# A graph network's first layer: degrees from a sum of one-hots made by GpSimd

### What does this kernel compute?

```python
def _L0_gnn_ref(x, edge_index, lin_w, lin_b, linl_w, linl_b, linr_w, ln_g, ln_b):
    n = x.shape[0]
    src, dst = (edge_index[0], edge_index[1])
    cnt = segment_sum(ones_like(dst), dst, num_segments=n)
    cnt = maximum(cnt, 1.0)[:, None]
    for i in range(3):
        xp = relu(x @ lin_w[i].T + lin_b[i])
        msg = xp[src]
        agg = segment_sum(msg, dst, num_segments=n) / cnt
        h = agg @ linl_w[i].T + linl_b[i] + x @ linr_w[i].T
        if i != 2:
            h = layernorm(relu(h), ln_g[i], ln_b[i])
        x = h
    return x
```

### What does the change do?

GpSimd adds the one-hots of a step's first 16 gathered chunks, group by group, into three tiles (`hot_sum`); TensorE multiplies these three by the column of ones once per step and counts only the 17th chunk, and those beyond it, singly. VectorE adds the two counts. ScalarE and GpSimd get waits for each other on the one-hots' buffers. In the same change: `make_further` compares with an expression in place of a shifted column made ahead; the root product and its copy move behind the sum in some steps; and the first instruction of VectorE's loop of the first layer is loaded at a given slot (150) of a block of code.

```diff
+        HEAD = 150
-                with nc.Fori(0, (b - a) // 2, engines=[eng.engine], hint_back_edge=True) as i:
+                placed_at = {eng.engine: HEAD} if l == 0 and eng.engine == nc.vector.engine else None
+                with nc.Fori(0, (b - a) // 2, engines=[eng.engine], hint_back_edge=True, head_slot=placed_at) as i:
...
+            def held_before(self, j):
+                return (self, j - GG) if j >= GG else (self.prev, j + GN - GG)
...
+            def add_hots(s, j):
+                at, n = s.slot(j * GJ), len(range(j * GJ, min((j + 1) * GJ, GP - 1)))
+                of = hot_sum[:, s.odd, 0:n * P]
+                hots = hotg[:, at:at + n, :].rearrange("p s n -> p (s n)")
+                if j == 0:
+                    pool.wait_ge(near_counted, s.window + 1)
+                    pool.sem_inc(passed, 1)
+                    pool.tensor_copy(of, hots).then_inc(near_added, 1)
+                else:
+                    pool.wait_ge(near_added, s.group(j) + GG)
+                    pool.sem_inc(passed, 1)
+                    pool.tensor_tensor(of, of, hots, ALU.add).then_inc(near_added, 1)
...
                     pool.wait_ge(near_used, s.group(j) + 1)
                     pool.sem_inc(passed, 1)
+                    before, k = s.held_before(j)
+                    if before.lit:
+                        add_hots(before, k)
...
-                if s.layer == 0:
+                if count:
                     last = mm(sums[s.par][:, s.w:s.w + 1], hot_of, ones[:, 0:1], False, False)
...
-                    last = sum_rows(s, rows3[:, s.slot(i), :], hotg[:, s.slot(i), :])
+                    last = sum_rows(s, rows3[:, s.slot(i), :], hotg[:, s.slot(i), :],
+                                    s.layer == 0 and (i == GP - 1 or not s.lit))
...
                 pe.wait_ge(averaged, s.ended(LEAD))
+                if s.lit:
+                    pe.wait_ge(near_added, s.group(GN) + GG)
+                    for i in range(GJ):
+                        last = mm(ps_degree, hot_sum[:, s.odd, i * P:(i + 1) * P], ones[:, 0:1], i == 0, i == GJ - 1)
+                    last.then_inc(near_counted, 1)
...
-                        if not s.first and t == ROOT_AT:
-                            take_root(s)
...
+                if not s.makes:
+                    take_root(s)
...
                 act.wait_ge(near_used, s.group(j) + 1)
+                act.wait_ge(near_added, s.group(j) + 1)
...
-                    last = dve.tensor_scalar(relx[:, k:k + 1], line[:, bass.ds(c + k, 1)],
-                                             base[:, bass.ds(pair, 1)], None, ALU.add)
-                last.then_inc(ext_rel, 1)
-                dve.wait_ge(ext_rel, e + 1)
                 for k, j in enumerate(js):
-                    last = make_lo(ext_lo[:, k, :], j * P, relx[:, k:k + 1])
+                    last = dve.tensor_scalar(ext_lo[:, k, :], iota[:, j * P:(j + 1) * P], base[:, bass.ds(pair, 1)],
+                                             line[:, bass.ds(c + k, 1)], ALU.subtract, ALU.is_equal)
...
-                    then(dve.tensor_scalar(degree[:, 0:n], total[:, s.w:s.w + n], 0.5, None, ALU.max))
+                    if s.lit:
+                        dve.wait_ge(projected, s.ended(LEAD))
+                        dve.tensor_scalar(degree[:, 0:1], ps_degree, total[:, s.w:s.w + 1], 0.5, ALU.add, ALU.max)
+                    m = 1 if s.lit else 0
+                    then(dve.tensor_scalar(degree[:, m:n], total[:, s.w + m:s.w + n], 0.5, None, ALU.max))
```

More of the change, by code:

```diff
@@ L139, in gnn_kernel @@
             .rearrange("o (a n) -> o a n", a=2)
+        hot_sum = own_h[:, cut_h + GS * 3 * D:cut_h + GS * 3 * D + 2 * GJ * P].rearrange("p (s c) -> p s c", s=2)
         ext = onehot[:, :, :, :].rearrange("p s k n -> p (s k n)").bitcast(BF16)
@@ L205, in gnn_kernel @@
         ps_left = ps_t[:, HB:HB + WIDE]
+        ps_degree = ps_t[:, HB + SW:HB + SW + 1]
         ps_iota, ps_one = ps_t[:, 0:P], ps_t[:, P:P + 1]
@@ L225, in gnn_kernel @@
         placed = sem("placed")
-        ext_hot, ext_used, ext_rel = sem("ext_hot"), sem("ext_used"), sem("ext_rel")
+        ext_hot, ext_used = sem("ext_hot"), sem("ext_used")
         left_sum, left_less, left_made = sem("left_sum"), sem("left_less"), sem("left_made")
@@ L234, in gnn_kernel @@
         near_apart, near_lit = sem("near_apart"), sem("near_lit")
+        near_added, near_counted = sem("near_added"), sem("near_counted")
         more_in, more_idx, more_rel, more_hot, more_used = (
@@ L348, in gnn_kernel @@
         LIT_AT = (1, 3, 5, 7, 10, 12)
-        ROOT_AT = 44
         def rel_slot(s, i):
             return i if s.near else i + PH
+        HEAD = 150
         LEAD = 2
@@ L663, in gathers_of @@
                     pool.wait_ge(parts_out[s.layer % 2], 48 * (NB, NBK, NB + NBK)[s.layer])
+            pool.sem_inc(near_added, GG)
             fetch_indices(Step(1, 1, False))
@@ L700, in _ @@
             pe.sem_inc(projected, LEAD)
+            pe.sem_inc(near_counted, 2)
             pe.wait_ge(in_con, 64)
@@ L808, in sum_degrees, with sum_rows @@
                     mm(sums[s.par][:, at:at + 1], of[:, h * P:(h + 1) * P], ones[:, 0:1], False, False)
-            def sum_rows(s, rows_of, hot_of):
+            def sum_rows(s, rows_of, hot_of, count):
                 for part in range(3):
                     last = mm(sums[s.par][:, 0:P], rows_of[:, part * D:(part + 1) * D], hot_of, False, False)
-                if s.layer == 0:
+                if count:
                     last = mm(sums[s.par][:, s.w:s.w + 1], hot_of, ones[:, 0:1], False, False)
@@ L832, in sum_more @@
                     pe.wait_ge(more_in, (near.count() + 1) * 16)
-                    sum_rows(s, rowsx, hotx).then_inc(more_used, 1)
+                    sum_rows(s, rowsx, hotx, s.layer == 0).then_inc(more_used, 1)
                     near.used()
@@ L950, in steps_of @@
                             pieces[t](s.prev)
-                        if not s.first and t == ROOT_AT:
-                            take_root(s)
                         if s.near and t % 7 == 6 and t > 7:
                             sum_near(s, t // 7 - 1)
-                    if s.first:
-                        take_root(s)
                     if s.near:
@@ L1217, in steps_of @@
                 elif s.prev:
-                    if not s.prev.makes:
-                        keep_root(s.prev)
                     collect(s.prev)
-                    if s.prev.makes:
-                        keep_root(s.prev)
+                    keep_root(s.prev)
                     spread(s.prev)
@@ L1238, in _ @@
             run_steps(act, steps_of)
+            collect(LAST)
             keep_root(LAST)
-            collect(LAST)
             spread(LAST)
@@ L1543, in make_near @@
                 dve.wait_ge(near_used, s.group(j) + 1)
+                if s.like == NBK - 1 and j < GG:
+                    dve.wait_ge(near_added, s.group(j) + 1)
                 for i in chunks(j):
```

### What did one profiled run look like?

How to read it: one execution, slowest core, us unless ns; L and a number is a source line. 1 busy time by engine, 2 the same in 40 slices (tenths; PEclk the granted TensorE clock), 3 DMA queues, 4 the chain that set the end, 5 groups by cost and what they waited for, 6 DMA issues and landing times.

```text
span 2663.9 us, 71939 instructions
## 1 busy us (share of the span) xinstructions
PE 2262.5 (85%) x21578; PEld 1965.6 (74%) x21579; DVE 1476.4 (55%) x4745; ACT 650.7 (24%) x1307; POOL 1655.7 (62%) x1776
## 2 busy tenths in 40 slices
PE   2698988898898999998999987888887878788786
PEld 2466766676677898887988977777777767777685
DVE  8778777787753333333343334545555645545554
ACT  1356666676540111111111120101111110101110
POOL 2124443444436777757777747777777777777774
PEclk9799999999999999999999998998999999899998
DMA  4424434534456777776777756555554555555552
GB/s 133 124 95 153 165 110 152 167 109 156 141 162 235 246 251 254 253 235 229 261 252 245 250 190 219 161 164 161 163 177 147 171 162 166 160 168 163 161 168 76
DMA packets 253825, 476.53 MB, mean 179 GB/s; under 512 B 126845, under 2 KB 191755, under 8 KB 247146
## 3 DMA queue, kind: packets, MB, share of 16 engines
q1 hardware_dynamic: 172506, 325.70, 35.6%
q0 software_dynamic: 68400, 142.83, 19.5%
q10 hardware_dynamic: 12768, 6.42, 0.8%
HBM read 384.85 MB, written 89.95 MB: 178 GB/s over the span
## 4 chain that ended last, share of the span: by engine, by line
PE 39%; POOL 14%; issue 14%; DVE 13%; DMA 11%; DVEq 5%; ACT 1%; SPq 0%; ACTq 0%; POOLq 0%
PE ps_h L705 20%; POOL rows_g L680 11%; DMA rows_g<-table,idx 4%; DMA own<-parts_dram,idxg 4%; PE ps_t L705 3%; PE ps_h L995 3%; POOL own L630 3%; PE ps_x L1023 3%; DMA idx<-src_c 3%; DVE own L1490 2%; DVE own L1478 2%; PE ps_x L705 2%; PE ps_b L1023 2%; DVEq L413 1%; PE ps_b L705 1%
## 5 line engine op out<-in xcount | busy, mean ns | idle before, releaser
L630 POOL DMA_INDIRECT own<-parts_dram,idxg x816 | 786.2, 963 | 584.4 <-PE ps_h L705 316.8
L680 POOL DMA_INDIRECT rows_g<-table,idx x832 | 787.1, 946 | 279.3 <-issue 271.6
L705 PE MATMUL ps_h<-ring,tab 128*128 128x256 bf16 (+2 forms) x7497 | 919.2, 272 | 10.2 <-issue 7.3
L705 PEld LDWEIGHTS ps_h<-ring,tab 128*128 128x128 bf16 (+1 forms) x7497 | 714.0, 99 | 136.5 <-issue 22.5
L995 PE MATMUL ps_h<-onehot,tab 128*128 x2432 | 322.4, 293 | 79.5 <-issue 60.9
L995 PEld LDWEIGHTS ps_h<-onehot,tab 128*128 128x128 f32 x2432 | 303.6, 205 | 85.8 <-issue 84.5
L1249 ACT ACTIVATE tab<-rows_g 128x1024 f32<-128x1024 f32 x104 | 109.9, 1057 | 927.4 <-DVE rows_g L1754 904.4
L1490 DVE TENSOR_SCALAR own<-iota,rows_g 128x392 bf16<-128x392 f16 x792 | 214.5, 326 | 66.1 <-issue 40.0
L1743 DVE SCALAR_TENSOR_TENSOR tab<-tab,con,ps_t 128x1024 int32 x152 | 189.7, 1274 | 37.1 <-issue 37.1
L705 PE MATMUL ps_h<-onehot,own 128*128 128x128 bf16 x2448 | 189.1, 219 | 24.6 <-DMA own<-parts_dram,idxg 24.2
L1727 DVE SCALAR_TENSOR_TENSOR onehot<-ps_t,con,dst_f 128x1024 f32 x152 | 194.4, 1279 | 3.7 <-issue 3.1
(11 more groups left out here) (205 smaller groups left out, 2566.8 us busy)
## 6 DMA issues: line engine op xcount, KB each, us to landing
ring<-adj_dram SPq DMA_DIRECT2D x32, 3136.0 KB
tab<-edge_t SPq DMA_DIRECT2D x104, 512.0 KB
tab<-dst_g SPq DMA_DIRECT2D x104, 512.0 KB
adj_dram<-ring SPq DMA_DIRECT2D x16, 3136.0 KB, 10.9
rows_g<-table,idx POOLq DMA_INDIRECT x832
own<-parts_dram,idxg POOLq DMA_INDIRECT x816
small<-xt_dram SPq DMA_DIRECT2D x48, 192.0 KB, 3.7
parts_dram<-tab SPq DMA_DIRECT2D x96, 96.0 KB
```

Of the source, the lines that this page charges most:

```text
L630: pool.indirect_dma_start(rows3[:, s.slot(i), :], None, parts_dram[s.layer % 2], bass.IndirectOffsetOnAxis(ap=idxg[:, s.odd, i:i + 1], axi ...
L680: pool.indirect_dma_start(rows_g[:, s, k, :], None, table, bass.IndirectOffsetOnAxis(ap=idx[:, s, k:k + 1], axis=0),).then_inc(gathered[s] ...
L705: return nc.tensor.matmul(at, lhs, rhs, start=start, stop=stop, skip_group_check=True)
```

### How fast was the old version?

| | |
|---|---|
| time, median of 3 runs | 2676.76 us (2673.3 to 2677.34) |
| the profiled execution, its time | 2665.71 us |
| its span in the profile | 2663.9 us |
| PE (TensorE) busy | 2262.5 us, 85% |
| DVE (VectorE) busy | 1476.4 us, 55% |
| ACT (ScalarE) busy | 650.7 us, 24% |
| POOL (GpSimd) busy | 1655.7 us, 62% |
| L630 POOL, indirect DMAs of the gathered rows | 816, 786.2 us |
| L1490 DVE, one-hots 128x392 | 792, 214.5 us |
| L1478 DVE, one-hots 128x128 or 128x256 | 792, 164.7 us |

### Did it help?

The kernel now needs 3.8% more time.

The changed kernel takes 2777.47 us (median of 4 runs, 2776.2 to 2779.16) against 2675.78 us for the kernel before: ratio 1.0384, 95% interval 1.0368 to 1.0399. It is slower by some 102 us.

What follows compares the result with a forecast made beforehand. VectorE, nearly without gaps, and TensorE, full when not waiting for one-hots, were taken to set the first layer's pace. Terms -21 -12 -4 +25 gave near -12 us: 2664 us, range 2630 to 2702 us.

Steps and rivals of the forecast that it cites:

- the sum itself, near -12 us: First layer's steps: -21 -12 -4 +25 us, near -12 us, giving 2664 us for the kernel.
- The strongest way to the other side: First layer: every addition holds VectorE in full (+50 us), loop's place brings nothing, near 2700 us; slower overall had 0.34.
- The additions hold VectorE; 25 us of 50 on the path: First layer: GpSimd's copies and additions, ninety operations, could hold VectorE some 50 us, 25 us expected on the path.
- GpSimd itself has room: First layer's steps: GpSimd can take one copy and five additions of 384 columns, 4 to 4.5 us per step.
- TensorE's 13 matmuls fewer per step: 4 us: First layer: 16 one-column matmuls removed against 3 added per step, at most 12 us over 15 steps, perhaps 4 showing.
- The shorter preparation of further chunks: 21 us: First layer, VectorE: two one-column additions fewer per further chunk, some 18 us, about 21 us with semaphore waits.
- The loop's new place: 12 us: VectorE's first-layer loop: placement may remove part of the 30.3 us idle ahead of the window's first operation; 12 us gain.
- The prediction's own alternative, that the place brings nothing: VectorE's first-layer loop: the new place may only move the 30.3 us idle ahead of the window's first operation.
- the estimate from the 1024-column row: GpSimd's additions in the first layer: 1024 columns took 2.11 us, so 384 columns take about 0.8 us.

### Why was the prediction wrong?

The main cause of the measured outcome is a piece of memory used twice. The new sums of one-hots lie on the helper buffer `least`, whose fill of 49 marks "no later group of edges". The spoilt fill makes every block of the second network look unready, so six of seven block updates, which the kernel before hid inside the loop over the edges, run behind it, 13.6 us each. With the buffer filled again before use, and nothing else altered, the changed kernel took 2691.9 us in place of 2777.5 us: 85.6 us, or 82.3 us when each is taken against the kernel before as it was timed beside it (19.4 and 101.7 us slower). The kernel before with only the fill set to 0 took 2748.6 us in its one run, 76 us more than it had, with the same seven updates at its end. What exact values the sums leave in `least` was not read out.

Point by point:

- **The step that failed** was the sum itself, near -12 us: it priced each operation the change touches in the first layer and took everything behind that layer as unchanged. It put where the new tile lies at nothing, without a reason, and the runs put it at 76 to 86 us. The strongest way to the other side, near 2700 us, stayed inside the first layer too. The line that places the sums, `hot_sum = own_h[...]`, is left out of the diff printed above; in the source it stands right below the definition of `least`, with the same first column.
- **The first layer alone** was forecast 12 us faster and was 19.4 us slower once the fill was renewed. The sign would have been wrong without the shared bytes too, though the kernel would then have ended within 8 us of the 2700 us of the way to the other side.
- **"The additions hold VectorE; 25 us of 50 on the path".** The mechanism was right and the size too small. With the fill renewed, additions of one column in place of up to 384 brought the kernel from 2691.9 to 2654.6 us: 37.3 us. VectorE was busy 45.7 us less in the first layer, so about four fifths of the hold showed in the time, where the prediction discounted half for stretches in which TensorE is the slower engine. A step has four additions of 384 columns and one of 128, not five of 384; those of 384 took 0.97 us and not 0.8. In the trace, with an addition of 0.90 us inside it, a triple of one-hots took 1.71 us in place of 0.77. The Trainium skill, "SBUF — State Buffer", section "Who interferes with whom", says that VectorE's two-port modes and GpSimd take one shared port pair under an exclusive lock, and the second to come blocks until the first is done. The trace agrees: the triple is longer by 0.94 us, the length of the addition.
- **"GpSimd itself has room".** Right. With the full additions TensorE waited 0.4 us in all for GpSimd's sums between 110 and 800 us, and never for gathered rows. With the short additions, whose waits are all those of the full ones, the kernel took 2654.6 us, and without any sums 2653.4 us; what the new waits and GpSimd's order cost, less what TensorE gained by its fewer matmuls, can't be told from noise.
- **"TensorE's 13 matmuls fewer per step: 4 us".** Not seen. The same two runs, with and without those matmuls, differ by 1.2 us the other way; the ranges of the two overlap. A small gain of TensorE may be hidden by the copies and short additions that remained, 7.5 and 21.9 us of GpSimd's time.
- **"The shorter preparation of further chunks: 21 us".** The size was met, the cause is not shown alone. With the sums and the loop's slot both taken out and the fill renewed, what is left is this and the later root product, and the kernel took 2651.1 us against 2672.5 us before. The later root product was not run apart from it. The sum also left a cost out: the new comparison took 323 ns on average against 258 ns for the old one, 6.0 us more over 92 of them, against the 19.4 us of additions that went. So there is some luck in the agreement.
- **"The loop's new place: 12 us".** Wrong. The prediction's own alternative, that the place brings nothing, came true. Without the sums by GpSimd the kernel took 2653.4 us with the first instruction of VectorE's loop at its given slot and 2651.1 us without, and VectorE's idle time ahead of the window's first operation was 29.0 and 30.6 us in 500 us. That the idle time is code loading was only argued, and no run shows what it is.

As a chain of runs: from the 2672.5 us of the kernel before, preparation, root product and slot together take off 19.1 us, all that belongs to the sums by GpSimd (additions, waits and fewer matmuls) adds 38.5 us, which gives 2691.9 us, and the spoilt fill makes it 2777.5 us. Each link is a difference of these same runs, so their meeting is no further evidence. Against the prediction's terms: +38.5 us where -4 and +25 stood, and -19 where -21 and -12 stood.

### What carries over to other kernels?

When a change gives a tile a new place in a shared buffer, look up everything else that lies on those bytes and for how long its contents must live, before pricing any instruction; a value set at the start and read a thousand microseconds later can be lost without an error in the output, as here, and show up only as lost overlap. In the profile, compare the end of the span from the last landmark on: a loss where the diff has no instruction may come from control data, as it did here, and not from engine time. Work moved to GpSimd beside one-hots of VectorE can be paid by VectorE even though GpSimd is idle enough: here the full additions took 64.8 us of GpSimd's time and the one-column ones 21.9 us, and for these 42.9 us VectorE was busy 45.7 us longer and the kernel took 37.3 us more.

### What was not expected of the hardware?

GpSimd's addition has a fixed part that the estimate from the 1024-column row missed. By medians, one column took 0.22 us, 128 columns 0.44 us and 384 columns 0.92 us; the means of the first and last, 0.29 and 0.97 us, are higher, as single ones took up to 0.92 and 1.59 us. So a column of bf16 costs about (0.92 - 0.44) / 256 = 1.9 ns. The f32 addition of 1024 columns took 2112 ns; if some 0.2 us of it were fixed too, which is an estimate from the one-column time, it comes to the same 1.9 ns a column. Halving the width of the numbers brought GpSimd nothing that these rows show.
